# Attention scores and attend as 64 x 64 quadrant matmuls, each in one visit a step, in two shared PSUM banks

## The diff under test

The scores are taken as 32 matmuls of 64 rows by 64 columns with 64 columns streamed, one for each head and sequence of the tile, and attend likewise; no operand holds zeros. `kbd` becomes `kT` (written by two copies of ScalarE instead of four) and `pbd` becomes `pT`. Head j of a pair goes to the j-th bank of a pair of PSUM banks `duo` for the scores, sequence b to the b-th bank for attend. Scores and attend of a step use the same two banks in turn, and each is done in one visit: scores after the second block of the q, k, v projection, attend after the fifth. The waits ahead of each stand before the last matmul of the projection block in front of it. The order on VectorE, ScalarE and GpSimd is changed to suit: both `subtract_max` follow each other, `exponential(1)` stands between the two `place_probs`, both `high_o` follow `keep_v(0)`, both `low_o` end VectorE's step, and both `normalise` come ahead of GpSimd's Newton steps. The other parts of the diff hand `duo` to the stage, rename the semaphores and drop the waits on the zeroed tiles.

```diff
@@ -77,7 +77,9 @@
         def sems(name, n):
             return [sem(f"{name}{k}") for k in range(n)]
 
-        bank = [ctx.enter_context(nc.psum_tensor(f"bank{k}", [P, BANK], F32)) for k in range(8)]
+        bank = [ctx.enter_context(nc.psum_tensor(f"bank{k}", [P, BANK], F32)) for k in range(5)]
+        duo = ctx.enter_context(nc.psum_tensor("duo", [P, 2, BANK], F32))
+        bank += [duo[:, 0, :], duo[:, 1, :], ctx.enter_context(nc.psum_tensor("bank7", [P, BANK], F32))]
 
 
         const_sb = sb("const_sb", [P, 3 * P])
...
@@ -142,12 +144,12 @@
         three_halves = a("three_halves", [P, NS])
         v_sb = a("v_sb", [P, 4, H * HD])
         qT = a("qT", [P, 2, PAIRS, P])
-        kbd = a("kbd", [P, 2, PAIRS, 2, P])
+        kT = a("kT", [P, 2, PAIRS, P])
         prob = a("prob", [P, 2, H * SEQ])
         s_max = a("s_max", [P, 2, HB])
         p_sum = a("p_sum", [P, 2, HB])
         p_inv = a("p_inv", [P, 2, HB])
-        pbd = a("pbd", [P, PAIRS, 2, P])
+        pT = a("pT", [P, PAIRS, 2, SEQ])
         o_hi = a("o_hi", [P, 2, PAIRS, P], F32R)
         o_lo = a("o_lo", [P, 2, PAIRS, P], F32R)
         tok_sum = a("tok_sum", [P, 2, 2])
...
@@ -221,9 +223,9 @@
 
 
         TR = [("xt", 0, 0, hf_done, 2), ("gt", 6, 0, tokT_done, 1),
-              ("pt", 4, 0, pbd_done, 2), ("pt", 4, 1, pbd_done, 2),
+              ("pt", 4, 0, pT_done, 2), ("pt", 4, 1, pT_done, 2),
               ("qt", 2, 0, qT_done, 2), ("qt", 2, 1, qT_done, 2),
-              ("kt", 2, 0, kbd_done, 2), ("kt", 2, 1, kbd_done, 2)]
+              ("kt", 2, 0, kT_done, 2), ("kt", 2, 1, kT_done, 2)]
 
         def tr_wait(eng, i, k):
 
...
@@ -338,6 +338,7 @@
                                             ALU.mult).then_inc(prob_done, 1)
 
                 normalise(0)
+                normalise(1)
                 newton(i, u)
                 t, r = i - 1, (u - 1) % 2
                 if live(t):
@@ -346,7 +347,6 @@
                         scale = rstd[:, r, b * HB:(b + 1) * HB].unsqueeze(2).broadcast_to((P, HB, HD))
                         pool.wait_ge(newt_step, NEWT_OPS * (i + LN_AHEAD + 1))
                         nc.gpsimd.tensor_tensor(view, view, scale, ALU.mult).then_inc(qkn_done, 1)
-                normalise(1)
 
             newton(-2, -2)
             low_weights(0)
@@ -470,15 +470,16 @@
                 def subtract_max(half):
                     t, r = i - 3, (u - 3) % 2
                     if live(t):
-                        scores = s_bank[:].rearrange("p (h m) -> p h m", m=SEQ)
-                        dve.wait_ge(s_full, 2 * t + half + 1)
+                        scores = duo[:, :, half * HB // 2 * SEQ:(half + 1) * HB // 2 * SEQ].rearrange("p j (c m) -> p j c m", m=SEQ)
+                        top = s_max[:, half, :].rearrange("p (j c) -> p j c", j=2)
+                        dve.wait_ge(s_full, t + 1)
                         need(dve, sub_done, 2 * (t - 1) + half + 1)
-                        nc.vector.tensor_reduce(s_max[:, half, :], scores, AX.X, ALU.max).then_inc(max_done, 1)
+                        nc.vector.tensor_reduce(top, scores, AX.X, ALU.max).then_inc(max_done, 1)
                         dve.wait_ge(max_done, 2 * t + half + 1)
                         need(dve, pt_full, 2 * (t - 2) + half + 1)
                         nc.vector.tensor_tensor(
-                            prob[:, r, half * BANK:(half + 1) * BANK].rearrange("p (h m) -> p h m", m=SEQ),
-                            scores, s_max[:, half, :].unsqueeze(2).broadcast_to((P, HB, SEQ)),
+                            prob[:, r, half * BANK:(half + 1) * BANK].rearrange("p (c j m) -> p j c m", j=2, m=SEQ),
+                            scores, top.unsqueeze(3).broadcast_to((P, 2, HB // 2, SEQ)),
                             ALU.subtract).then_inc(sub_done, 1)
 
                 def sum_probs(half):
@@ -493,14 +494,14 @@
                         need(dve, prob_done, 2 * (t - 1) + half + 1)
                         nc.vector.reciprocal(p_inv[:, half, :], p_sum[:, half, :]).then_inc(inv_done, 1)
 
-                def low_o(half):
+                def low_o(b):
                     t, r = i - 4, (u - 4) % 2
                     if live(t):
-                        part = slice(half * PAIRS // 2, (half + 1) * PAIRS // 2)
-                        dve.wait_ge(ohi_done, 2 * t + half + 1)
+                        seq = slice(b * SEQ, (b + 1) * SEQ)
+                        dve.wait_ge(ohi_done, 2 * t + b + 1)
                         need(dve, op_full, t - 1)
-                        nc.vector.tensor_tensor(o_lo[:, r, part, :], pv_bank[:].rearrange("p (c n) -> p c n", n=P),
-                                                o_hi[:, r, part, :].bitcast(F32), ALU.subtract).then_inc(olo_done, 1)
+                        nc.vector.tensor_tensor(o_lo[:, r, :, seq], duo[:, b, :].rearrange("p (c n) -> p c n", n=SEQ),
+                                                o_hi[:, r, :, seq].bitcast(F32), ALU.subtract).then_inc(olo_done, 1)
 
                 copy_raw(0)
                 if not (isinstance(i, int) and i == 0):
@@ -511,6 +512,7 @@
                     low_weights(NQK + 1)
                 copy_raw(1)
                 subtract_max(0)
+                subtract_max(1)
                 reduce(0)
                 reduce(1)
                 copy_raw(2)
@@ -519,13 +521,12 @@
                     dve.wait_ge(gate_full, t + 1)
                     need(dve, gexp_done, t)
                     nc.vector.tensor_reduce(g_max[:], logit, AX.X, ALU.max, negate=True).then_inc(gmax_done, 1)
+                sum_probs(0)
                 copy_raw(3)
-                sum_probs(0)
+                sum_probs(1)
                 reduce(2)
                 reduce(3)
-                low_o(0)
                 guess(i, u)
-                subtract_max(1)
                 if live(t):
                     r = (u - 6) % 4
                     dve.wait_ge(gexp_done, t + 1)
@@ -541,7 +542,7 @@
                 if not (isinstance(i, int) and i == 0):
                     ln_apply(i - 1, u - 1)
                 tok_apply(i - 1, u - 1)
-                sum_probs(1)
+                low_o(0)
                 low_o(1)
 
             def centre(n):
...
@@ -660,27 +660,27 @@
                     if live(t):
                         src = tr_bank[half][:].rearrange("p (c n) -> p c n", n=P)
                         act.wait_ge(pt_full, 2 * t + half + 1)
-                        need(act, pv_full, 2 * (t - 1) + half + 1)
+                        need(act, pv_full, t)
                         for j in range(2):
                             for b in range(2):
                                 last = nc.scalar.copy(
-                                    pbd[b * SEQ:(b + 1) * SEQ, half * 4:half * 4 + 4, j, b * SEQ:(b + 1) * SEQ],
+                                    pT[b * SEQ:(b + 1) * SEQ, half * 4:half * 4 + 4, j, :],
                                     src[j * HD:(j + 1) * HD, :, b * SEQ:(b + 1) * SEQ])
-                        last.then_inc(pbd_done, 1)
-
-                def high_o(half):
+                        last.then_inc(pT_done, 1)
+
+                def high_o(b):
                     t, r = i - 4, (u - 4) % 2
                     if live(t):
-                        act.wait_ge(pv_full, 2 * t + half + 1)
+                        act.wait_ge(pv_full, t + 1)
                         need(act, op_full, t - 1)
-                        nc.scalar.copy(o_hi[:, r, half * PAIRS // 2:(half + 1) * PAIRS // 2, :],
-                                       pv_bank[:].rearrange("p (c n) -> p c n", n=P)).then_inc(ohi_done, 1)
+                        nc.scalar.copy(o_hi[:, r, :, b * SEQ:(b + 1) * SEQ],
+                                       duo[:, b, :].rearrange("p (c n) -> p c n", n=SEQ)).then_inc(ohi_done, 1)
 
                 def keep_v(half):
                     t, r = i - 1, (u - 1) % 4
                     if live(t):
                         act.wait_ge(qkv_full, NW * t + 5 + half)
-                        need(act, pv_full, 2 * (t - 4) + 2)
+                        need(act, pv_full, t - 3)
                         if isinstance(t, int) and t < 4:
                             act.wait_ge(wvo_lod, t + 1)
                         nc.scalar.copy(v_sb[:, r, half * BANK:(half + 1) * BANK],
@@ -695,6 +695,7 @@
                     nc.scalar.copy(tokT[:], tr_bank[1][:, 0:D].rearrange("p (k n) -> p k n", n=P)).then_inc(tokT_done, 1)
                 exponential(0)
                 place_probs(0)
+                exponential(1)
                 place_probs(1)
                 if live(t):
                     act.wait_ge(tok_meaned, t + 1)
@@ -708,29 +709,24 @@
                     need(act, gate_done, t)
                     nc.scalar.activation(g_exp[:], logit, ACT.Exp, bias=g_max[:, 0:1],
                                          accum_out=g_sum[:]).then_inc(gexp_done, 1)
-                high_o(0)
                 t, r = i - 2, (u - 2) % 2
                 if live(t):
```

(102 more changed lines are left out.)

## What the kernel has to compute

```python
shift = silu(t) @ W_ada.T + b_ada
h = _ln(x, ln1_g, ln1_b) + shift
qkv = (h @ Wqkv.T).reshape(b, n, 3, H, HD)           # H, HD = 16, 64; n = 64
q = _ln(qkv[:, :, 0].transpose(0, 2, 1, 3), qn_g, qn_b)
k = _ln(qkv[:, :, 1].transpose(0, 2, 1, 3), kn_g, kn_b)
v = qkv[:, :, 2].transpose(0, 2, 1, 3)
scores = einsum('bhnd,bhmd->bhnm', q, k) / sqrt(HD)
attn = softmax(scores, axis=-1)
o = einsum('bhnm,bhmd->bhnd', attn, v)
x = x + o.transpose(0, 2, 1, 3).reshape(b, n, H * HD) @ Wout.T
tok = x.reshape(-1, d)
gate = softmax(tok @ Wgate.T, axis=-1)
vals, idx = top_k(gate.T, tok.shape[0] // E)          # E = 8
g = _ln(tok[idx_flat], mlp_g, mlp_b)                  # then fc1, gelu, fc2, times vals, added back into tok
```

## The kernel as it stood

| what | value |
|---|---|
| time, median of three | 1796.91 us |
| span of the profiled execution | 1804.0 us |
| its own time | one of the three above, 1796.32 to 1806.24 us; which one is not recorded |
| PE busy | 1697.2 us (94%) |
| DVE busy | 1287.5 us (71%) |
| ACT busy | 1174.9 us (65%) |
| POOL busy | 962.1 us (53%) |
| steps of stage A from 400 to 1000 us (h_lo, L322, once a step) | 31 |
| scores (L782), x992 in 400 to 1000 us | 67.8 us busy |
| attend (L797), x992 in 400 to 1000 us | 66.3 us busy |
| kbd copies (L730), 4 a step | 776 ns each |
| pbd copies (L666), 8 a step | 366 ns each |

### Its profile

One profiled execution on the slowest core, in us unless ns is written; L12 is line 12 of the kernel. 1 busy time (PEld: TensorE's weight loads), 2 busy tenths in 40 slices (PEclk: granted clock), 3 DMA queues, 4 the chain that ended last, 5 costly groups with the idle time before them and its releaser, 6 DMA issues. The chain is left out here.

```text
span 1804.0 us, 41220 instructions
## 1 busy us (share of the span) xinstructions
PE 1697.2 (94%) x13040; PEld 1456.0 (81%) x13040; DVE 1287.5 (71%) x2854; ACT 1174.9 (65%) x2347; POOL 962.1 (53%) x1603
## 2 busy tenths in 40 slices
PE   5999999999999999999999999998547999999998
PEld 3788888888888888888888888887446898878897
DVE  8877777777777777777777777775685666656753
ACT  3877777777777777777777777777106444554453
POOL 7755455455454554554554554544205777656763
PEclk9999999999999999999999999999657999999999
DMA  4001010010010010010000100000302334323332
GB/s 137 19 15 32 25 35 24 23 35 23 23 35 23 23 35 23 23 35 23 29 30 23 35 23 23 31 19 28 114 0 63 73 79 95 84 61 72 71 72 24
DMA packets 56622, 75.00 MB, mean 42 GB/s; under 512 B 8160, under 2 KB 50400, under 8 KB 54496
## 3 DMA queue, kind: packets, MB, share of 16 engines
q1 hardware_dynamic: 44256, 56.92, 9.7%
q0 software_dynamic: 12288, 17.05, 5.9%
HBM read 48.51 MB, written 25.43 MB: 41 GB/s over the span
## 5 line engine op out<-in xcount | busy, mean ns | idle before, releaser
L768 PE MATMUL bank<-w_hi,h_hi 128*128 128x512 f32 x768 | 332.3, 433 | 4.4 <-POOL w_lo L297 2.2
L337 POOL TENSOR_TENSOR prob<-prob,p_inv 128x512 f32<-128x512 f32 x128 | 133.5, 1043 | 373.7 <-DVE p_inv L494 373.7
L768 PE MATMUL bank<-w_lo,h_hi 128*128 128x512 f32 x768 | 306.3, 399 | 0.0
L768 PE MATMUL bank<-w_hi,h_lo 128*128 128x512 f32 x768 | 305.2, 397 | 0.0
L348 POOL TENSOR_TENSOR raw<-raw,rstd 128x512 f32<-128x512 f32 x256 | 259.7, 1046 | 5.0
L647 ACT ACTIVATE sq<-raw 128x512 f32<-128x512 f32 x256 | 153.8, 624 | 97.5 <-DVE raw L458 97.4
L730 ACT ACTIVATE kbd<-bank,col_sb 64x512 f32<-64x512 f32 x256 | 198.7, 776 | 3.4
L666 ACT COPY pbd<-bank 64x256 f32<-64x256 f32 x512 | 187.6, 366 | 11.2
L458 DVE COPY raw<-bank 128x512 f32<-128x512 f32 x256 | 175.7, 687 | 8.9 <-PE bank L768 6.1
L466 DVE TENSOR_REDUCE ss<-sq 128x8 f32<-128x512 f32 x256 | 163.4, 679 | 25.0 <-ACT sq L647 24.6
L768 PEld LDWEIGHTS bank<-w_hi,h_hi 128*128 128x128 f32 x768 | 146.1, 190 | 35.2 <-issue 11.0
(11 more groups left out here) (145 smaller groups left out, 4347.6 us busy)
## 6 DMA issues: line engine op xcount, KB each, us to landing
tokx<-row SPq DMA_DIRECT2D x64, 132.0 KB, 1.8
xs<-in_x SPq DMA_DIRECT2D x64, 128.0 KB, 2.1
xr<-in_x SPq DMA_DIRECT2D x64, 128.0 KB, 2.1
out_x<-tok SPq DMA_DIRECT2D x64, 128.0 KB, 2.0
f_raw<-in_fc1T SPq DMA_DIRECT2D x8, 1024.0 KB
f_raw<-in_fc2T SPq DMA_DIRECT2D x8, 1024.0 KB, 4.8
raw<-in_wqkvT SPq DMA_DIRECT2D x4, 512.0 KB, 5.9
v_sb<-in_wqkvT SPq DMA_DIRECT2D x2, 512.0 KB, 8.0
```

The costliest lines, as they stand in the source:

```text
L337: nc.gpsimd.tensor_tensor(part, part, p_inv[:, half, :].unsqueeze(2).broadcast_to((P, HB, SEQ)), ALU.mult).then_inc(prob_done, 1)
L768: last = nc.tensor.matmul(qkv_bank[b % 3][:], hh[:, r, k, :], ww[:, k, cut], start=n == 0, stop=n == 3 * KD - 1)
```

## Measured

Change in run time: +0.87%.

The changed kernel takes 1817.46 us (1815.17 to 1818.61, four runs) against 1801.2 us (1796.32 to 1806.24, four runs): 0.9% slower, ratio 1.0087, 95% interval 1.006 to 1.0113. The time lies within the range of 1750 to 2000 us, but 38 us under the 1855 us named as likeliest. Stage A of the kernel before ends in its trace at 1281.5 us, and not at about 1240 us; by then only its last tiles are under way.

The account below looks back on a forecast made before the run. The prediction took TensorE to bound stage A. A new wait of +1.4 us less 0.35 us saved on visits gave about +1.05 us a step, +63 us over some 60 steps; predicted 1855 us, range 1750 to 2000.

Parts of the forecast that it names:

- TensorE decides in stage A: Stage A, 400 to 700 us: TensorE busy 299.81 of 300, so its list of work and any new wait set the time.
- A new wait of about 1.4 us a step at the second block of query transposes: TensorE arrives at 4.8 us, but ScalarE's second four copies, behind exponential 1, end at 6.2: about 1.4 us waited each step.
- the other reason that the prediction named: Scores 1 and attend 0 left the gap before the second query transposes, so TensorE arrives there already at 4.8 us.
- the time saved on ScalarE's copies of the keys: ScalarE's saved 1.6 us on `kbd` lies behind the new wait and brings nothing.
- Two visits of quadrant matmuls cost 3.8 us a step: Scores and attend on TensorE: 2 x 1.9 us at 27 ns a record, against about 4.2 us before, saving 0.35 us.
- 53, 27 and 13 ns: Spacing per record on TensorE: visits take 7.2 us (3 more), 3.8 us (0.35 saved) or 2.1 us (2 less) a step.
- the strongest way to a faster kernel: Four quadrants overlap fully: visits save 2 us against 1.4 of waiting, time near 1758 us; faster by over 1% had 0.25.
- Nothing else changes: Each stage A step was summed from the wait, +1.4 us, and the visits, -0.35 us, alone.
- The sum, +63 us and 1855 us: +1.4 - 0.35 = about +1.05 us a step over some 60 steps of stage A, +63 us; predicted 1855 us.
- the forecast of "slower": Whole kernel slower by over 1%, chance 0.65; within 1% had 0.10, faster by over 1% 0.25.

## Looking back

### Why the prediction was wrong

The main cause of the outcome: the quadrants did save TensorE time in each step, and two costs ate it. One was foreseen, a wait of about 1.4 us a step on ScalarE; the other was not, a stop of about 2 us at each turn of TensorE's loop, whose longer body has to be fetched again (some 41 us in all). With TensorE's steps written out and the second exponential of ScalarE put behind its second group of copies again, the kernel ran in 1740.6 us, 3.4% under the kernel before (ratio 0.9658); with both costs in place it is 0.9% over it.

- **TensorE decides in stage A, so its list of work and its waits set the time.** Right. TensorE was busy 299.8 of 300 us before. After the change it was busy 274.1 of 300 us, and what its waits lost or gave back showed in the time: moving one 0.63 us exponential on ScalarE shortened the step by 0.65 us (18.68 to 18.03).
- **A new wait of about 1.4 us a step at the second block of query transposes, because ScalarE now does an exponential between the two groups of copies that free the transpose banks.** Right, in place and size. The second block of transposes starts 1.82 us after the first instead of 0.39 us, 1.43 us late. The cause is half of it: with the exponential behind the second group, as in the kernel before, the idle time there fell from 73.8 to 37.7 us in all, and the time to 1774.43 us, 43 us less. What is left, about 0.55 us a step, belongs to the other reason that the prediction named: TensorE reaches this place sooner, as a visit of scores and one of attend no longer stand ahead of it. That the time saved on ScalarE's copies of the keys (3.16 us before, 1.46 us after) brings nothing was not tested by itself; the waits of TensorE between 80 and 1240 us name nothing but these probabilities and the turns.
- **Two visits of quadrant matmuls cost 3.8 us a step, 0.35 us less than the four visits before.** This is the first step that failed. The prediction took 27 ns a record, half the spacing of before, though it had said itself that its rows could not separate 53, 27 and 13 ns. The two visits cost 2.18 us between their first matmul and what follows, 17 ns a record, since all four overlap: with the four quadrants ordered so that only two alternate a visit takes 1.84 us, and with each quadrant's eight matmuls in a row 3.34 us. The four visits before took 3.94 us measured in the same way, so the saving is about 1.8 us a step and not 0.35. The prediction had named this, full overlap with the wait eating most of it, as the strongest way to a faster kernel, and the ordinary step shows it: 1.8 saved and 1.4 waited give -0.4, and the step went from 19.16 on average to 18.68 us, -0.48.
- **Nothing else changes: the sum has no term for anything but the visits and the wait.** Here a term was missing, the second step that failed. 64 more matmul records a step, each with a weight load, make 440 loads and matmuls a step in place of 312 (8270 matmul records in 53 steps became 11661, 156 and 220 a step), and TensorE's loop holds four steps: 1760 in place of 1248. Before, the loop fetched no instructions between 400 and 1000 us; after, it fetched 78 packets. Each of the 12 jumps back left TensorE without work for about 2 us, with packets bunched around it, and nine of them then at the 1.2 GHz level (granted clock 0.50) for 3.4 us: 3.4 us lost a jump on average and 40.6 us in all. Two runs show that the jump and the size of the body do it, and not the quadrants. With TensorE's steps written out the gaps went and the time was 1778.1 us, 39 us less. The kernel before, with eight steps in the body (2496 loads and matmuls) and no quadrant, had the gap at each of its five jumps and took 1817.62 us, ratio 1.0086.
- **The sum, +63 us and 1855 us.** The change cost 16 us (the sum added to 1796.91 us is 1860 us; why 1855 us was named is not said). Over 53 steps in the middle of the stage the steps themselves gave -23.0 us (1015.4 us before, 992.4 us with the changed steps written out) where +56 (53 x 1.05) had been forecast, and the jumps gave +40.6 where nothing had been. That the kernel came out slower, as forecast, is luck: it did so only because the unforeseen cost of the loop stood in for that of the visits, which had been overrated. Had the loop been left out, the forecast of "slower" would have been wrong (1778.1 us, 1.4% faster).

The Trainium skill, Runtime: NRT & Kernel Launch, section Instruction fetch mechanics, says that TensorE has 128 KiB of instruction memory (2048 instructions), refilled in blocks of 16 KiB, and that a taken branch whose target isn't in the current window of two such pages has to wait until the page is fetched. The traces agree on the block and on the stall: 167 packets carry 2.74 MB, 16.4 KB each, the written-out code has no gap, and loop bodies with 1760 and 2496 loads and matmuls have one at each jump. They don't agree on the sizes. Written out, four steps of the changed kernel take 7 packets or about 115 KB (an estimate from 28 packets in 300 us of steps of 18.7 us), so by the 128 KiB this body would still fit, and yet it was fetched again. The body of 1248 loads and matmuls, at the same bytes each about 81 KB (an estimate as well), is well over two pages, and yet it turned without a fetch. The waits and register instructions of a loop are not in these counts, and no run here sought the limit itself. The same section calls fetching mostly hidden; that holds for the written-out code (28 packets in 300 us, no gap).

The Trainium skill, TensorE: Matmul & The Clock Gate, Part 3: Packing small matmuls, says that several matmuls addressed to different tiles of the array run in it at the same time. The three orders agree: 52 ns a record within one quadrant, 29 ns with two in turn, 17 ns with four.

What stays open: how much of the 17 ns is streaming and how much is the rate at which loads and matmuls can be taken in (four times 13 ns would be the 52 ns of one quadrant). What TensorE waits for in the 1.7 us between the landing of the packet of instructions ahead of a gap and the next matmul is not shown. Where between 1248 and 1760 loads and matmuls a loop body begins to be fetched again was not sought. Why the clock fell at nine of the 12 turns and not at the other three is not known: the gaps before it overlap in length (1.75 to 2.15 us against 1.71 to 1.93 us). The 0.53 us that TensorE still idles in most steps, waiting for the transposed probabilities, with the exponential moved wasn't removed.

### What to carry to other kernels

Cutting matmuls into more and smaller ones is paid for in instructions: before doing it in a loop, count the loads and matmuls of the loop body on TensorE, and look whether the instruction queue moves anything inside the loop. Small matmuls gained here only where neighbours in the list use different parts of the array: a visit of 32 took 1.09 us with the four quadrants in turn, 1.84 us with two and 3.34 us with one, against 1.94 us for the same scores in 16 larger matmuls. The order to choose is the one with all quadrants in turn. When two visits are joined into one, the work that stood between a buffer's writer and its next user goes too: follow each shared buffer once round with the new distances.

### What the runs showed of the hardware that was not expected

- A TensorE loop of 1248 loads and matmuls turned without any fetch and without a gap; one of 1760 lost 3.4 us at each turn on average, and one of 2496 lost 3.9 us. Part of that is the clock. At nine of the 12 turns of the body of 1760, after 1.75 to 2.15 us idle, it was granted at 0.50 for 3.4 us, and such a turn cost 3.6 to 4.0 us. At the other three, after 1.71, 1.93 and 1.93 us idle, it stayed at 1.00, and the turn cost 2.0 to 2.2 us. The 1.18 us idle in each step left it at 1.00 in the step shown.
- The written-out code moved 131 packets of instructions in one execution, the loop with its 12 jumps 167: three more for each jump.
- A float32 64 x 64 matmul with 64 columns leaves two records; they follow each other at 52 ns each within one quadrant, at 29 ns with two quadrants in turn (rows or columns alike) and at 17 ns with four.
